# Attention with scores held in vector form: the far queries' maxima move from GpSimd to VectorE, two small steps move with them

## The chip, the cores and the metric

One core of a Trainium2 chip. The metric is the time of one execution on the device in microseconds; the kernel before took 3860.78 us in the median of three runs (3860.14 to 3863.77).

## The reference, cut to what matters

The program is a layer of two blocks: a state-space recurrence with a mixture of experts, and then attention with a feed-forward part. The change touches the second block alone. Its attention is over the 64 channels of a head, not over tokens: for each token and head, query channel i looks at key channels k up to i.

```python
Q = (x @ Wq + bq).reshape(b, s, H, C) * inv_sqrt_c      # H = 16 heads, C = 64 channels
K = (x @ Wk + bk).reshape(b, s, H, C)
V = (x @ Wv + bv).reshape(b, s, H, C)
scores = jnp.einsum('bshq,bshk->bshqk', Q, K)
mask = jnp.triu(jnp.ones((C, C), dtype=bool), 1)
scores = jnp.where(mask, -jnp.inf, scores)
w = jax.nn.softmax(scores, axis=-1)
attn = jnp.einsum('bshqk,bshk->bshq', w, V).reshape(b, s, HID)
x = x + (attn @ Wo + bo) + ffn(xn)                      # gate, up, silu, down
```

## The kernel before, in words

4096 tokens are worked off in 32 tiles of 128, a token to a partition. `attention_and_ffn` runs all five engines through the same list of 24 chunks per tile (`NCH`); each engine has its own loop, and semaphores alone tie them together. A tile's 64 query channels fall into a near half (0 to 31, `q[0]`, `m[0]`) and a far half (`q[1]`, `m[1]`). Chunks 0 to 7 are the near triangle (near queries, near keys), 8 to 15 the rectangle of far queries and near keys, 16 to 23 the far triangle; `unit_of(c)` says which half of the queries a chunk uses. A chunk of a triangle holds 256 to 2048 scores per token, a chunk of the rectangle 2048.

Per chunk c:

- VectorE multiplies queries with keys into a ring of six slots (`products`, line 1203 for the rectangle, 1204 for triangles), and three chunks later the exponentials with values into a ring of four (`times_v`, chunk c - 3). Keys and values come from the PSUM banks `kp` and `vp`, which ScalarE fills.
- GpSimd subtracts the row maxima `m` (line 1272).
- ScalarE takes the exponential (line 1356).
- TensorE adds up with transposes: `sum_den` of chunk c, then what `prepare` has for that chunk, then `sum_num` of chunk c - 1 (line 1514).

The maximum of q*k over the allowed keys needs no search through scores: VectorE scans the running maximum and minimum of the keys (`k_top`, `k_low`, lines 1420 and 1423, at chunks 8, 9, 12 and 13 of the tile before), and the maximum is relu(q) * k_top - relu(-q) * k_low. ScalarE writes relu(q) to `m[h]` and relu(-q) to `fall` (`keep_q`, line 1301 on). `maxima(t, h, step)` on GpSimd (line 1244 on) then does three operations over 512 elements: two multiplies with the turned keys, and the subtraction. For the near half of the next tile they stand behind chunks 21, 22 and 23; for the far half of the same tile behind chunks 2, 3 and 4.

ScalarE's extra work is hung on chunks too: `keep_q` of the far half behind exp 0, the copy of the near values to `vp` (`show_v`, line 1331) behind exp 1, that of the far values behind exp 17, the scanned keys' copies (`keep_k`, line 1297) behind exp 7 and exp 11, the reciprocal of the last tile's sums behind exp 2. On TensorE `prepare` (line 1553 on) places the projections: the far values at chunk 11, once the far keys have left the bank `work`.

The order is thus written out by hand, in tables such as these:

```python
MAXIMA_HERE, MAXIMA_NEXT = {2: 0, 3: 1, 4: 2}, {21: 0, 22: 1, 23: 2}
SHOW_V, SHOW_K_FAR, SHOW_K_NEXT = {1: 0, 17: 1}, 13, 21
SCAN = {8: (0, 0), 9: (0, 1), 12: (1, 0), 13: (1, 1)}
DIVIDE_PAST, DIVIDE_HERE = {5: 0, 6: 1, 7: 2}, {20: 0, 21: 1, 22: 2}
```

Of the kernel before, what the change touches and what calls it, by code (L numbers as in the profile page):

```python
# [6 lines left out]
ALU = mybir.AluOpType  # L7
# [21 lines left out]
H, C = 16, 64  # L29
# [1075 lines left out]
def attention_and_ffn(nc, k, io, scratch):  # L1105
    with ExitStack() as ctx:
# [23 lines left out]

        x2_in, y_out, padded = (a.sem(s) for s in ("x2_in", "y_out", "padded"))
        xT_in = [a.sem(f"xT_in{u}") for u in range(2)]
        work_done, k_out, q_out, v_out, up_out, scanned, max_step = (
            a.sem(s) for s in ("work_done", "k_out", "q_out", "v_out", "up_out", "scanned", "max_step"))
        kp_ready, vp_ready, mult_done, sub_done, exp_done, pv_done = (
            a.sem(s) for s in ("kp", "vp", "mult", "sub", "exp", "pv"))
        num_done, den_done, log_done, inv_ready, newton = (
# [15 lines left out]
        def count(t, c):  # L1153

            return t * NCH + (c + 1)
# [8 lines left out]
        def unit_of(c):  # L1164
            return 0 if c < NTRI else 1
# [14 lines left out]
                return view(slot(ring, c)[:], [[w, ROWS], [1, HALF]], PREFIX[c % 2])  # L1180
            return view(slot(ring, c)[:], [[w + H, ROWS], [1, triangle(c)[1]]], c % 2 * ROWS * H)

        def by_row(ap):

            return bass.AP(tensor=ap.tensor, offset=ap.offset, ap=[ap.ap[0], ap.ap[1], [H, RANGE], [1, H]])

# [13 lines left out]
        def multiply(out, other, keys, c):  # L1200

            if is_rect(c):
                return nc.vector.tensor_tensor(by_row(out), by_row(other), keys, ALU.mult)  # L1203
            return nc.vector.tensor_tensor(out, other, keys, ALU.mult)  # L1204

        def lead(ring, i):
# [3 lines left out]
        with nc.Block() as block:  # L1210
# [30 lines left out]

            @block.gpsimd
            def _(pool):
                def maxima(t, h, step):

                    n = t * 2 + h
                    turned = lambda x: view(x[:], [[1, RANGE], [C, H]], h * RANGE)
                    rows = lambda x: view(x[:], [[H, RANGE], [1, H]])
                    if step == 0:
                        pool.wait_ge(scanned, t * 4 + 4)  # L1250
                        pool.wait_ge(q_out, n + 1)
                        nc.gpsimd.tensor_tensor(rows(m[h]), turned(k_top), rows(m[h]), ALU.mult).then_inc(max_step, 1)
                    elif step == 1:
                        nc.gpsimd.tensor_tensor(rows(fall), turned(k_low), rows(fall), ALU.mult).then_inc(max_step, 1)
                    else:
                        pool.wait_ge(max_step, n * 3 + 2)
                        nc.gpsimd.tensor_tensor(m[h][:, 0:HALF], m[h][:, 0:HALF], fall[:], ALU.subtract
                                                ).then_inc(max_step, 1)

                def gated(t):  # L1260
                    pool.wait_ge(silu_done, t + 1)
                    nc.gpsimd.tensor_tensor(hid[:], hid[:], gu_sb[:, :, 1], ALU.mult).then_inc(hid_done, 1)

                MAXIMA_HERE, MAXIMA_NEXT = {2: 0, 3: 1, 4: 2}, {21: 0, 22: 1, 23: 2}
                GATED = 20

                def tile(t, u):
                    for c in range(NCH):
                        if c in (0, NTRI):
                            pool.wait_ge(max_step, t * 6 + (3 + 3 * unit_of(c)))  # L1270
                        pool.wait_ge(mult_done, count(t, c))
                        nc.gpsimd.tensor_tensor(part(s_slot, c), part(s_slot, c), by_query(m[unit_of(c)][:], c),  # L1272
                                                ALU.subtract).then_inc(sub_done, 1)
                        if c in MAXIMA_HERE:
                            maxima(t, 1, MAXIMA_HERE[c])
                        if c in MAXIMA_NEXT:
                            maxima(t + 1, 0, MAXIMA_NEXT[c])
                        if c == GATED:
                            gated(t)

                for x in (q[0], q[1], m[0], m[1]):
                    nc.gpsimd.memset(x[:, HALF:QL], 0.0).then_inc(padded, 1)
                for i in range(PV_RING):
                    nc.gpsimd.memset(lead(pv_slot, i), 0.0).then_inc(padded, 1)
                pool.wait_ge(padded, 4 + PV_RING)
                for step in range(3):
                    maxima(0, 0, step)
                tile_loop(pool, tile)

            @block.scalar  # L1290
            def _(act):
# [9 lines left out]
                def keep_q(t, h, use, bank=work):  # L1301

                    n = t * 2 + h
                    act.wait_ge(work_done, use)
                    past = (t - 1) * NCH + (NCH if h else NTRI)
                    wait(act, mult_done, past)
                    nc.scalar.copy(q[h][:, 0:HALF], bank[:])
                    wait(act, sub_done, past)
                    nc.scalar.activation(m[h][:, 0:HALF], bank[:], ACT.Relu)
                    wait(act, max_step, n * 3)  # L1310
                    nc.scalar.activation(fall[:], bank[:], ACT.Relu, scale=-1.0).then_inc(q_out, 1)

                def keep_v(n, use, bank=work):
# [30 lines left out]
                    wait(act, acc_done, t)  # L1344
                    nc.scalar.activation(hid[:], gu_sb[:, :, 0], ACT.Silu).then_inc(silu_done, 1)

                SHOW_V, SHOW_K_FAR, SHOW_K_NEXT = {1: 0, 17: 1}, 13, 21
                KEEP_Q1, KEEP_V1, KEEP_Q0, KEEP_V0 = 0, 13, 19, 22
                SUMS_PAST, SUMS_HERE = 2, 14
                KEEP_UP, SILU = {4: 0, 15: 1, 17: 2}, 18  # L1350
# [1 line left out]

                def tile(t, u):
                    for c in range(NCH):
                        act.wait_ge(sub_done, count(t, c))
                        nc.scalar.activation(part(s_slot, c), part(s_slot, c), ACT.Exp, scale=C ** -0.5  # L1356
                                             ).then_inc(exp_done, 1)
                        if c in SHOW_V:
                            show_v(t, SHOW_V[c])
                        if c == KEEP_Q1:  # L1360
                            keep_q(t, 1, t * NWORK + 5)
                        if c == SUMS_PAST and not first(t):
                            reciprocal(t - 1, 1)
                        if c == SUMS_HERE:
                            reciprocal(t, 0)
                        if c == KEEP_V1:
                            keep_v(t * 2 + 1, work_use(t, "V1"))
                        if c in KEEP_UP:
                            r = KEEP_UP[c]
                            keep_up(t, r, work_use(t, f"U{r}"))  # L1370
                        if c == SILU:
                            silu(t)
                        if c in KEEP_K:
                            keep_k(t + 1, 1 - u, KEEP_K[c])
                        if c == KEEP_Q0:
# [17 lines left out]
            def _(dve):  # L1393
# [19 lines left out]
                def scan(t, half, step, use, bank=work):  # L1413

                    flat = lambda x: x[:].rearrange("p h c -> p (h c)")
                    cols = slice(half * HALF, (half + 1) * HALF)
                    if step == 0:
                        dve.wait_ge(work_done, use)
                        wait(dve, max_step, t * 6)
                        v.tensor_tensor_scan(k_top[:, cols], flat(keep_max), bank[:], 0.0, ALU.add, ALU.max  # L1420
                                             ).then_inc(scanned, 1)
                    else:
                        v.tensor_tensor_scan(k_low[:, cols], flat(keep_min), bank[:], 0.0, ALU.add, ALU.min  # L1423
                                             ).then_inc(scanned, 1)

                def divide(t, h, step):

# [21 lines left out]

                SCAN = {8: (0, 0), 9: (0, 1), 12: (1, 0), 13: (1, 1)}  # L1450
                DIVIDE_PAST, DIVIDE_HERE = {5: 0, 6: 1, 7: 2}, {20: 0, 21: 1, 22: 2}
                OUTPUT = 14

                def tile(t, u):
                    for c in range(NCH):
                        products(t, c)
                        if c >= LAG:
                            times_v(t, c - LAG)
                        elif not first(t):
                            times_v(t - 1, NCH + c - LAG)  # L1460
# [25 lines left out]
            def _(pe):  # L1486
# [66 lines left out]
                def prepare(t, u, c):  # L1553
# [7 lines left out]
                    elif c == 8:  # L1561
                        pe.wait_ge(k_out, t * 2 + 3)
                        project(t + 1, 1 - u, 1, 1)
                    elif c == 11:
                        pe.wait_ge(k_out, t * 2 + 4)
                        project(t, u, 2, 1)
                    elif c == 13:
# [137 lines left out]
```

## Time and profile before

| what | value |
|---|---|
| runs | 3860.78 us median, 3860.14 to 3863.77 |
| profiled execution | 3862.61 us, its span 3860.9 us |
| TensorE busy, mean granted clock | 3495.7 us (91%), 0.968 |
| GpSimd busy | 3336.2 us (86%) |
| VectorE busy | 3242.6 us (84%) |
| ScalarE busy | 1971.3 us (51%) |
| chain that ended last | TensorE 53%, VectorE 13%, issue 8% |

Busy shares are means over all stages, and the attention stage is the last three quarters of the span. A row of the trace gives start, duration, engine, line, operation, the tiles that it writes and reads, and in brackets the engine's idle time before it and what ended it. TensorE's granted clock is a share of 2.4 GHz.

### The profile page before, as it was taken

What the parts mean: (1) busy time and instruction counts of PE and PEld (TensorE: products, weight loads), DVE (VectorE), ACT (ScalarE), POOL (GpSimd) and SP (SyncE); (2) the same over time, 40 slices, a digit from 0 to 9 for tenths busy, and PEclk for the clock granted to TensorE, in tenths of its full rate; (3) what the DMA queues carried; (4) which work ended last, traced back from release to release, by engine and by line L of the source; (5) the groups of instructions that cost most, each with busy time, mean ns of one, the idle gap of its engine ahead of it and who ended that gap; (6) DMA issues with size and microseconds to landing.
All of it is one profiled execution on the core that took longest, in us unless ns stands there. A gap on an engine that the chain in (4) does not pass through costs nothing.

```text
span 3860.9 us, 72041 instructions
## 1 busy us (share of the span) xinstructions
PE 3495.7 (91%) x25958; PEld 3085.0 (80%) x25958; DVE 3242.6 (84%) x3708; ACT 1971.3 (51%) x2535; POOL 3336.2 (86%) x1499
## 2 busy tenths in 40 slices
PE   5594999978899999999999999999999999999999
PEld 4243888866788888888888888888888888888888
DVE  8332666647899999999999998999999999999998
ACT  1010333335565555556656555655555566565565
POOL 1676565631999999999999999999999999999997
PEclk8697999989999999999999999999999999999999
DMA  9323566677000000000000000000000000000000
GB/s 379 133 103 121 177 190 198 192 245 272 4 5 5 5 5 5 5 5 7 5 5 9 5 5 5 5 5 5 5 5 6 5 7 5 8 5 5 5 5 5
DMA packets 110926, 210.08 MB, mean 54 GB/s; under 512 B 16643, under 2 KB 77315, under 8 KB 110598
## 3 DMA queue, kind: packets, MB, share of 16 engines
q1 hardware_dynamic: 84486, 141.70, 11.3%
q0 software_dynamic: 21504, 59.93, 4.1%
q8 instruction: 191, 3.13, 0.3%
q10 hardware_dynamic: 4608, 4.20, 0.3%
q14 instruction: 137, 1.12, 0.1%
HBM read 184.14 MB, written 107.74 MB: 76 GB/s over the span
## 4 chain that ended last, share of the span: by engine, by line
PE 53%; DVE 13%; issue 8%; ACT 1%; DVEq 0%; POOL 0%; DMA 0%; ACTq 0%; POOLq 0%
PE at_num L1514 20%; PE at_den L1514 18%; PE at_work L1492 8%; DVE at_s L1203 5%; PE at_work L1502 4%; DVE at_pv L1203 4%; PE at_misc L1540 2%; DVE at_k_low L1423 2%; PE at_misc L1546 1%; DVE at_k_top L1420 1%; DVE at_pv L1204 1%; ACT at_k_far L1297 0%; ACT at_s L1356 0%; DVEq L49 0%; DVEq L1407 0%
## 5 line engine op out<-in xcount | busy, mean ns | idle before, releaser
L1272 POOL TENSOR_TENSOR at_s<-at_s,at_m 128x2048 f32<-128x2048 f32 (+7 forms) x768 | 2511.6, 3305 | 23.3 <-DVE at_s L1203 15.2
L1356 ACT ACTIVATE at_s<-at_s 128x2048 f32<-128x2048 f32 (+7 forms) x768 | 1080.7, 1418 | 645.1 <-POOL at_s L1272 643.0
L1514 PE MATMUL at_den<-k_ident,at_s 128*128 128x128 f32 x9216 | 1136.1, 273 | 64.1 <-ACT at_s L1356 64.0
L1514 PE MATMUL at_num<-k_ident,at_pv 128*128 128x128 f32 x9216 | 1141.6, 274 | 0.6 <-DVE at_pv L1204 0.6
L1514 PEld LDWEIGHTS at_num<-k_ident,at_pv 128*128 128x128 f32 x9216 | 1047.7, 142 | 107.9 <-issue 97.4
L1514 PEld LDWEIGHTS at_den<-k_ident,at_s 128*128 128x128 f32 x9216 | 1037.9, 141 | 95.9 <-ACT at_s L1356 59.6
L1204 DVE TENSOR_TENSOR at_pv<-at_s,at_vp 128x2048 f32<-128x2048 f32 (+7 forms) x512 | 690.3, 1348 | 187.3 <-ACT at_vp L1331 165.2
L1204 DVE TENSOR_TENSOR at_s<-at_q,at_kp 128x2048 f32<-128x2048 f32 (+7 forms) x512 | 689.5, 1347 | 4.7 <-ACT at_kp L1326 3.3
L1203 DVE TENSOR_TENSOR at_pv<-at_s,at_vp 128x2048 f32<-128x2048 f32 x256 | 583.9, 2281 | 0.0
L1203 DVE TENSOR_TENSOR at_s<-at_q,at_kp 128x2048 f32<-128x2048 f32 x256 | 581.2, 2271 | 0.0
L1492 PE MATMUL at_work<-k_region,at_xT 128*128 128x512 f32 x776 | 379.7, 613 | 89.3 <-ACT at_k_far L1297 81.4
L693 POOL DMA_INDIRECT picked<-moe_yo,moe_row x256 | 270.6, 1057 | 182.4 <-DVE moe_row L787 123.7
L140 POOL DMA_INDIRECT slot_x<-s_xn,s_slot x192 | 191.8, 999 | 140.0 <-DMA slot_x<-k_region 76.2
L1492 PEld LDWEIGHTS at_work<-k_region,at_xT 128*128 128x128 f32 x776 | 134.1, 193 | 192.1 <-issue 94.8
L715 PE MATMUL moe_gu<-moe_xT,moe_w 128*128 128x128 f32 x2048 | 276.7, 278 | 6.1 <-DVE moe_xT L837 5.9
L715 PEld LDWEIGHTS moe_gu<-moe_xT,moe_w 128*128 128x128 f32 x2048 | 250.4, 193 | 15.6 <-DVE moe_xT L837 14.1
L754 ACT ACTIVATE moe_gate<-moe_gu 128x128 f32<-128x128 f32 x256 | 71.1, 278 | 294.3 <-PE moe_gu L715 294.3
L1502 PE MATMUL at_work<-at_xT,k_region 128*128 128x128 f32 x1536 | 187.2, 275 | 0.0
L831 DVE TENSOR_TENSOR moe_hid<-moe_gate,moe_gu 128x128 f32<-128x128 f32 x256 | 73.4, 287 | 132.5 <-ACT moe_gate L754 127.7
L1297 ACT COPY at_k_near<-at_work 128x256 f32<-128x256 f32 x65 | 24.2, 373 | 312.7 <-DVE at_k_low L1423 312.7
L1502 PEld LDWEIGHTS at_work<-at_xT,k_region 128*128 128x128 f32 x1536 | 179.1, 192 | 0.0
L706 PE MATMUL moe_tr<-k_ident,moe_x 128*128 128x128 f32 x512 | 100.6, 279 | 62.0 <-DMA moe_x<-slot_x 61.8
(240 smaller groups left out, 3365.4 us busy)
## 6 DMA issues: line engine op xcount, KB each, us to landing
moe_w<-experts SPq DMA_DIRECT2D x256, 384.0 KB
slot_x<-k_region SPq DMA_DIRECT2D x16, 2144.0 KB, 25.4
moe_x<-slot_x SPq DMA_DIRECT2D x256, 134.0 KB, 2.3
cmb_y<-picked SPq DMA_DIRECT2D x32, 768.0 KB, 8.4
at_xT<-xT SPq DMA_DIRECT2D x33, 128.0 KB, 2.0
e_x<-u SPq DMA_DIRECT2D x4, 1024.0 KB, 9.4
picked<-moe_yo,moe_row POOLq DMA_INDIRECT x256, 3.0
xT<-cmb_xT ACTq DMA_DIRECT2D x32, 128.0 KB, 6.1
```

The costliest lines, as they stand in the source:

```text
L140: nc.gpsimd.indirect_dma_start(scratch["slot_x"], bass.IndirectOffsetOnAxis(ap=k.slot[:, n, j:j + 1], axis=0), k.xn[:, n, :], None).then_i ...
L693: pool.indirect_dma_start(scratch["picked"], bass.IndirectOffsetOnAxis(ap=row[i % 2][:, j:j + 1], axis=0), yo[j][:], None).then_inc(y_out[ ...
L706: ins = nc.tensor.transpose(tr[j % 2][:, c, :], xr[:, j, c * P:(c + 1) * P], k.ident[:])
L715: ins = nc.tensor.matmul(gu[j % 2][:, s, :], w[j][:, (2 * s + c) * P:(2 * s + c + 1) * P], xT[j][:, c, :], start=(c == 0), stop=(c == DC - 1))
L1203: return nc.vector.tensor_tensor(by_row(out), by_row(other), keys, ALU.mult)
L1204: return nc.vector.tensor_tensor(out, other, keys, ALU.mult)
L1272: nc.gpsimd.tensor_tensor(part(s_slot, c), part(s_slot, c), by_query(m[unit_of(c)][:], c), ALU.subtract).then_inc(sub_done, 1)
L1356: nc.scalar.activation(part(s_slot, c), part(s_slot, c), ACT.Exp, scale=C ** -0.5).then_inc(exp_done, 1)
L1423: v.tensor_tensor_scan(k_low[:, cols], flat(keep_min), bank[:], 0.0, ALU.add, ALU.min).then_inc(scanned, 1)
L1492: ins = nc.tensor.matmul(bank[:], xT[u][:, c, :], wqkv[which][:, c, cols], start=(c == 0), stop=(c == DC - 1))
L1502: ins = nc.tensor.matmul(work[:, (2 * s + h) * P:(2 * s + h + 1) * P], w[:, c, tile * P:(tile + 1) * P], xT[u][:, c, :], start=(c == 0), s ...
L1514: ins = nc.tensor.matmul(dst[:, b * P:(b + 1) * P], buf[:, at:at + P], k.ident[:], start=(c in (0, NTRI) and x == 0 and b == 0), stop=Fals ...
```

## The change

GpSimd keeps the near half's three operations (`near_maxima`). The far half's go to VectorE as `far_maxima`: both multiplies right behind product 5, the subtraction right behind product 6. The semaphore `max_step` becomes `max_near` and `max_far`. ScalarE copies the near values to `vp` at the head of a tile, ahead of exp 0. TensorE projects the far values at chunk 12.

```diff
-                def maxima(t, h, step):
+                def near_maxima(t, step):
...
-                MAXIMA_HERE, MAXIMA_NEXT = {2: 0, 3: 1, 4: 2}, {21: 0, 22: 1, 23: 2}
+                MAXIMA_NEXT = {21: 0, 22: 1, 23: 2}
...
-                        if c in (0, NTRI):
-                            pool.wait_ge(max_step, t * 6 + (3 + 3 * unit_of(c)))
+                        if c == 0:
+                            pool.wait_ge(max_near, t * 3 + 3)
+                        if c == NTRI:
+                            pool.wait_ge(max_far, t * 3 + 3)
...
-                        if c in MAXIMA_HERE:
-                            maxima(t, 1, MAXIMA_HERE[c])
                         if c in MAXIMA_NEXT:
-                            maxima(t + 1, 0, MAXIMA_NEXT[c])
+                            near_maxima(t + 1, MAXIMA_NEXT[c])
...
-                    wait(act, max_step, n * 3)
+                    if h:
+                        act.wait_ge(max_near, t * 3 + 3)
+                    else:
+                        wait(act, max_far, t * 3)
                     nc.scalar.activation(fall[:], bank[:], ACT.Relu, scale=-1.0).then_inc(q_out, 1)
...
-                SHOW_V, SHOW_K_FAR, SHOW_K_NEXT = {1: 0, 17: 1}, 13, 21
+                SHOW_V_FAR, SHOW_K_FAR, SHOW_K_NEXT = 17, 13, 21
...
                     for c in range(NCH):
+                        if c == 0:
+                            show_v(t, 0)
                         act.wait_ge(sub_done, count(t, c))
...
-                        if c in SHOW_V:
-                            show_v(t, SHOW_V[c])
+                        if c == SHOW_V_FAR:
+                            show_v(t, 1)
...
+                def far_maxima(t, step):
+
+                    if step == 0:
+                        dve.wait_ge(q_out, t * 2 + 2)
+                        v.tensor_tensor(by_row(m[1]), by_head(k_top, 1), by_row(m[1]), ALU.mult).then_inc(max_far, 1)
+                        v.tensor_tensor(by_row(fall), by_head(k_low, 1), by_row(fall), ALU.mult).then_inc(max_far, 1)
+                    else:
+                        dve.wait_ge(max_far, t * 3 + 2)
+                        v.tensor_tensor(m[1][:, 0:HALF], m[1][:, 0:HALF], fall[:], ALU.subtract).then_inc(max_far, 1)
...
-                OUTPUT = 14
+                OUTPUT, FAR_MAXIMA = 14, {5: 0, 6: 1}
...
                         products(t, c)
+                        if c in FAR_MAXIMA:
+                            far_maxima(t, FAR_MAXIMA[c])
                         if c >= LAG:
...
-                    elif c == 11:
+                    elif c == 12:
                         pe.wait_ge(k_out, t * 2 + 4)
                         project(t, u, 2, 1)
```

VectorE, chunks 5 and 6 of a tile. Before (`at_s` are products, `at_pv` products with values, `at_den1` the division of the last tile):

```order
L1204 TENSOR_TENSOR at_s5<-at_q0,at_kp 128x4x320
L1204 TENSOR_TENSOR at_pv2<-at_s2,at_vp 128x4x384
L1431 TENSOR_TENSOR at_den1<-at_den1,at_inv 128x512
L1204 TENSOR_TENSOR at_s0<-at_q0,at_kp 128x4x128
L1204 TENSOR_TENSOR at_pv3<-at_s3,at_vp 128x4x192
```

Now:

```order
L1212 TENSOR_TENSOR at_s5<-at_q0,at_kp 128x4x320
L1443 TENSOR_TENSOR at_m1<-at_k_top,at_m1 128x512
L1444 TENSOR_TENSOR at_fall<-at_k_low,at_fall 128x512
L1212 TENSOR_TENSOR at_pv2<-at_s2,at_vp 128x4x384
L1454 TENSOR_TENSOR at_den1<-at_den1,at_inv 128x512
L1212 TENSOR_TENSOR at_s0<-at_q0,at_kp 128x4x128
L1447 TENSOR_TENSOR at_m1<-at_m1,at_fall 128x512
L1212 TENSOR_TENSOR at_pv3<-at_s3,at_vp 128x4x192
```

The three operations stand between product 5 and `times_v` 2, and between product 6 and `times_v` 3.

ScalarE, from the last exp of a tile to the third of the next. Before:

```order
L1356 ACTIVATE at_s5<-at_s5 128x4x192
L1356 ACTIVATE at_s0<-at_s0 128x4x512
L1307 COPY at_q1<-at_work 128x512
L1309 ACTIVATE at_m1<-at_work 128x512
L1311 ACTIVATE at_fall<-at_work 128x512
L1356 ACTIVATE at_s1<-at_s1 128x4x64
L1331 COPY at_vp<-at_v 128x512
L1356 ACTIVATE at_s2<-at_s2 128x4x384
```

Now:

```order
L1368 ACTIVATE at_s5<-at_s5 128x4x192
L1341 COPY at_vp<-at_v 128x512
L1368 ACTIVATE at_s0<-at_s0 128x4x512
L1314 COPY at_q1<-at_work 128x512
L1316 ACTIVATE at_m1<-at_work 128x512
L1321 ACTIVATE at_fall<-at_work 128x512
L1368 ACTIVATE at_s1<-at_s1 128x4x64
L1368 ACTIVATE at_s2<-at_s2 128x4x384
```

The copy to `vp` moved from behind exp 1 to ahead of exp 0.

TensorE, chunks 11 to 13 (`at_work` with `at_xT1` as the input is the projection of the far values). Before:

```order
L1514 MATMUL at_den1<-k_ident,at_s5 128x128 x16
L1492 MATMUL at_work<-k_region,at_xT1 128x512 x2
L1514 MATMUL at_num1<-k_ident,at_pv2 128x128 x16
L1514 MATMUL at_den1<-k_ident,at_s0 128x128 x16
L1514 MATMUL at_num1<-k_ident,at_pv3 128x128 x16
```

Now:

```order
L1539 MATMUL at_den1<-k_ident,at_s5 128x128 x16
L1539 MATMUL at_num1<-k_ident,at_pv2 128x128 x16
L1539 MATMUL at_den1<-k_ident,at_s0 128x128 x16
L1517 MATMUL at_work<-k_region,at_xT1 128x512 x2
L1539 MATMUL at_num1<-k_ident,at_pv3 128x128 x16
```

The projection moved behind `sum_num` 10 and `sum_den` 12.

## Rows read from the trace of the kernel before

**Rows 1.** Timeline of SyncE's queue: output stores of tiles 0 and 30.

```profile
1111.43 0.34 SPq L1229 DMA_DIRECT2D out<-at_out_sb  x1
...
3806.91 0.35 SPq L1229 DMA_DIRECT2D out<-at_out_sb  x1
```

**Rows 2.** Windows, two tiles: length; busy PE, PEld, DVE, ACT, POOL; clock; DMA share, GB/s.

```profile
2100.30:2191.28 90.98, 86.80 (x691) 79.22 (x691) 84.37 (x60) 52.99 (x54) 88.58 (x32) 1.00 0.02 5
2191.28:2280.55 89.27, 85.08 (x679) 77.51 (x678) 84.07 (x60) 53.00 (x54) 88.55 (x32) 1.00 0.02 6
```

**Rows 3.** Window behind TensorE's wait for the far keys, in one tile.

```profile
2096.20:2099.40 3.20, 3.20 (x8) 1.70 (x9) 3.20 (x2) 3.20 (x2) 2.74 (x2) 0.69 0.00 0
```

**Rows 4.** Timeline of TensorE: the far values' projection.

```profile
2276.42 1.98 PE L1492 MATMUL at_work<-k_region,at_xT 128*128 128x512 f32 x4 [2.62 <-ACT at_k_far L1297]
```

**Rows 5.** Waits of VectorE from 1990 to 3790 us (20 tiles): sum, times, longest.

```profile
DVE at_pv L1204 <- ACT at_vp L1331: 105.4, 20, 5.4
```

**Rows 6.** Timeline of VectorE in one tile: `times_v` 23 and 0, product 5, `times_v` 2, product 14.

```profile
2227.37 0.95 DVE L1204 TENSOR_TENSOR at_pv<-at_s,at_vp 128x768 f32<-128x768 f32 x1
...
2234.39 2.29 DVE L1204 TENSOR_TENSOR at_pv<-at_s,at_vp 128x2048 f32<-128x2048 f32 x1 [5.20 <-ACT at_vp L1331]
...
2238.05 1.48 DVE L1204 TENSOR_TENSOR at_s<-at_q,at_kp 128x1280 f32<-128x1280 f32 x1
2239.45 1.75 DVE L1204 TENSOR_TENSOR at_pv<-at_s,at_vp 128x1536 f32<-128x1536 f32 x1
...
2275.61 2.26 DVE L1203 TENSOR_TENSOR at_s<-at_q,at_kp 128x2048 f32<-128x2048 f32 x1
```

**Rows 7.** Timeline of ScalarE in the same tile: exp 0, the copy to `vp`.

```profile
2229.90 1.91 ACT L1356 ACTIVATE at_s<-at_s 128x2048 f32<-128x2048 f32 x1 [5.12 <-POOL at_s L1272]
...
2233.69 0.61 ACT L1331 COPY at_vp<-at_v 128x512 f32<-128x512 f32 x1
```

**Rows 8.** Timeline of GpSimd: chunks 14 on, 0 to 2, far maxima, next 14.

```profile
2188.66 26.56 POOL L1272 TENSOR_TENSOR at_s<-at_s,at_m 128x2048 f32<-128x2048 f32 x7 [0.70 <-DVE at_s L1203]
...
2225.31 8.66 POOL L1272 TENSOR_TENSOR at_s<-at_s,at_m 128x2048 f32<-128x2048 f32 x3 [0.17 <-DVE at_s L1204]
2233.91 1.56 POOL L1252 TENSOR_TENSOR at_m<-at_k_top,at_m 128x512 f32<-128x512 f32 x1
...
2277.95 13.89 POOL L1272 TENSOR_TENSOR at_s<-at_s,at_m 128x2048 f32<-128x2048 f32 x3 [0.32 <-DVE at_s L1203]
```

**Rows 9.** Groups of GpSimd by shape, 1990 to 3790 us: busy, mean ns.

```profile
L1272 POOL TENSOR_TENSOR at_s<-at_s,at_m 128x1280 f32<-128x1280 f32 x40 | 117.8, 2944 | 0.0
L1272 POOL TENSOR_TENSOR at_s<-at_s,at_m 128x1024 f32<-128x1024 f32 x40 | 96.0, 2399 | 0.0
L1272 POOL TENSOR_TENSOR at_s<-at_s,at_m 128x768 f32<-128x768 f32 x40 | 73.5, 1837 | 0.0
L1252 POOL TENSOR_TENSOR at_m<-at_k_top,at_m 128x512 f32<-128x512 f32 x40 | 62.5, 1563 | 9.6 <-ACT at_fall L1311 8.4
...
L1272 POOL TENSOR_TENSOR at_s<-at_s,at_m 128x512 f32<-128x512 f32 x40 | 51.7, 1293 | 0.0
```

**Rows 10.** A group of VectorE in the routing stage, both inputs in SBUF.

```profile
L321 DVE TENSOR_TENSOR rt_cmpa<-rt_cmpa,rt_cmpb 128x512 f32<-128x512 f32 x4 | 2.8, 692 | 0.1
```

**Rows 11.** Timeline of GpSimd in the stage before attention.

```profile
875.49 0.23 POOL L928 TENSOR_SCALAR cmb_rstd<-cmb_mv 128x4 f32<-128x4 f32 x1 [21.93 <-DVE cmb_mv L992]
...
886.81 2.23 POOL L928 TENSOR_SCALAR cmb_rstd<-cmb_mv 128x4 f32<-128x4 f32 x1 [9.96 <-DVE cmb_mv L992]
```

**Rows 12.** Timeline of VectorE at the second of these.

```profile
886.67 2.28 DVE L954 TENSOR_TENSOR k_region<-k_region,cmb_last 128x2048 f32<-128x2048 f32 x1
```

**Rows 13.** Timeline of GpSimd in the routing stage.

```profile
12.33 1.67 POOL L220 TENSOR_TENSOR rt_rstd<-rt_rstd,k_minus_half 128x8 f32<-128x8 f32 x1
...
17.02 1.94 POOL L220 TENSOR_TENSOR rt_rstd<-rt_rstd,k_minus_half 128x8 f32<-128x8 f32 x1
```

**Rows 14.** Timeline of VectorE at the second of these.

```profile
16.46 2.65 DVE L304 TENSOR_SCALAR s_xn<-e_x,rt_mv,rt_rstd 128x256 f32<-128x256 f32 x8
```

More of the change, by code:

```diff
@@ L1132, in attention_and_ffn @@
         xT_in = [a.sem(f"xT_in{u}") for u in range(2)]
-        work_done, k_out, q_out, v_out, up_out, scanned, max_step = (
-            a.sem(s) for s in ("work_done", "k_out", "q_out", "v_out", "up_out", "scanned", "max_step"))
+        work_done, k_out, q_out, v_out, up_out, scanned, max_near, max_far = (
+            a.sem(s) for s in ("work_done", "k_out", "q_out", "v_out", "up_out", "scanned", "max_near", "max_far"))
         kp_ready, vp_ready, mult_done, sub_done, exp_done, pv_done = (
@@ L1181, in part, with by_head, by_row, in_rows @@
             return view(slot(ring, c)[:], [[w + H, ROWS], [1, triangle(c)[1]]], c % 2 * ROWS * H)
-        def by_row(ap):
+        def by_head(x, h):
+            return view(x[:], [[1, RANGE], [C, H]], h * RANGE)
+        def by_row(x):
+            return view(x[:], [[H, RANGE], [1, H]])
+        def in_rows(ap):
             return bass.AP(tensor=ap.tensor, offset=ap.offset, ap=[ap.ap[0], ap.ap[1], [H, RANGE], [1, H]])
@@ L1202, in multiply @@
             if is_rect(c):
-                return nc.vector.tensor_tensor(by_row(out), by_row(other), keys, ALU.mult)
+                return nc.vector.tensor_tensor(in_rows(out), in_rows(other), keys, ALU.mult)
             return nc.vector.tensor_tensor(out, other, keys, ALU.mult)
@@ L1243, in _ @@
             def _(pool):
-                def maxima(t, h, step):
-                    n = t * 2 + h
-                    turned = lambda x: view(x[:], [[1, RANGE], [C, H]], h * RANGE)
-                    rows = lambda x: view(x[:], [[H, RANGE], [1, H]])
+                def near_maxima(t, step):
                     if step == 0:
                         pool.wait_ge(scanned, t * 4 + 4)
-                        pool.wait_ge(q_out, n + 1)
-                        nc.gpsimd.tensor_tensor(rows(m[h]), turned(k_top), rows(m[h]), ALU.mult).then_inc(max_step, 1)
+                        pool.wait_ge(q_out, t * 2 + 1)
+                        nc.gpsimd.tensor_tensor(by_row(m[0]), by_head(k_top, 0), by_row(m[0]), ALU.mult
+                                                ).then_inc(max_near, 1)
                     elif step == 1:
-                        nc.gpsimd.tensor_tensor(rows(fall), turned(k_low), rows(fall), ALU.mult).then_inc(max_step, 1)
-                    else:
-                        pool.wait_ge(max_step, n * 3 + 2)
-                        nc.gpsimd.tensor_tensor(m[h][:, 0:HALF], m[h][:, 0:HALF], fall[:], ALU.subtract
-                                                ).then_inc(max_step, 1)
+                        nc.gpsimd.tensor_tensor(by_row(fall), by_head(k_low, 0), by_row(fall), ALU.mult
+                                                ).then_inc(max_near, 1)
+                    else:
+                        pool.wait_ge(max_near, t * 3 + 2)
+                        nc.gpsimd.tensor_tensor(m[0][:, 0:HALF], m[0][:, 0:HALF], fall[:], ALU.subtract
+                                                ).then_inc(max_near, 1)
                 def gated(t):
@@ L1286, in _ @@
                 for step in range(3):
-                    maxima(0, 0, step)
+                    near_maxima(0, step)
                 tile_loop(pool, tile)
@@ L1418, in scan @@
                         dve.wait_ge(work_done, use)
-                        wait(dve, max_step, t * 6)
+                        wait(dve, max_near, t * 3)
+                        wait(dve, max_far, t * 3)
                         v.tensor_tensor_scan(k_top[:, cols], flat(keep_max), bank[:], 0.0, ALU.add, ALU.max
```

## The prediction

> **What bounds the kernel now.** I read the outputs on SyncE's queue first, since they mark the tiles. Tile 0's result leaves at 1111.43 us and tile 30's at 3806.91 us [rows 1]: 30 tiles in 2695.5 us, 89.85 us each. The attention stage is therefore some 75% of the run, and a change inside its tile counts 32 times.
>
> Next the windows over single tiles. A usual tile lasts 89.27 us, about every third one 90.98 us [rows 2]. In both GpSimd is busy for 88.6 us, VectorE for some 84, TensorE for 85 to 87. Three engines lie within 5 us of one another, so no busy share settles what the change does; the order of the waits must. The 1.7 us between the two kinds of tile are a clock matter: behind a 2.6 us wait for the far keys [rows 4] the granted clock over the next 3.2 us was 0.69 of 2.4 GHz in one tile, so partly at the 1.2 GHz level [rows 3], while the mean of the usual tile is 1.00.
>
> The waits then show where VectorE's missing 5 us go: 105.4 us in 20 waits for `vp`, the values' copy in PSUM, always at the first near product of a tile [rows 5].
>
> The timelines of one usual tile give the loop that sets its length. GpSimd starts its subtraction of chunk 14 at 2188.66 (it had waited 0.70 us for VectorE's product 14) and again at 2277.95, 89.29 us later, behind VectorE's product 14 of 2275.61 [rows 6, 8]. Between them:
> 1. GpSimd alone, from 2188.66 to its subtraction of chunk 0 at 2225.31: 36.65 us [rows 8].
> 2. Chunk 0: subtraction, then ScalarE's exp from 2229.90, which lasts 1.91 us, then `keep_q` for the far queries, exp of chunk 1, and only then the copy to `vp` at 2233.69 [rows 7]. VectorE's `times_v` 0 starts at 2234.39 after 5.20 us of idling [rows 6]. From 2225.31 that is 9.08 us.
> 3. VectorE without a gap from 2234.39 to product 14, and the subtraction behind it at 2277.95: 43.56 us.
>
> GpSimd's own work in the stretch of 2 and 3 fills it nearly to the brim, which is why its idle time is so small; both loops are nearly tight.
>
> **The change part by part.**
>
> *Near values first.* The copy to `vp` moves ahead of exp 0. It must wait for `times_v` 23 of the tile before, which ends at 2228.32 [rows 6]; the copy takes 0.6 us, so it ends near 2229.0, before exp 0 could start at 2229.90. It costs nothing there. `times_v` 0 then waits for exp 0 alone: 2229.90 + 1.91 + 0.09 (from the end of the copy, 2233.69 + 0.61, to `times_v` 0 there were 0.09 us) = 2231.90 instead of 2234.39. **Minus 2.49 us** in step 2. Exp 0 itself cannot come earlier, since it hangs on GpSimd's 36.65 us, which hold the near maxima and the `gated` product and which nothing here alters.
>
> *Maxima off GpSimd.* Three operations per tile go, the multiplies at 1.56 us each [rows 9]. They all lie in steps 2 and 3, where GpSimd ends up waiting for product 14 anyway. The removal gives nothing beyond letting VectorE's gain count.
>
> *Maxima on VectorE.* Three 128x512 operations. The same form with both inputs in SBUF took 692 ns [rows 10]; a neighbour on VectorE starts 0.08 us before the one in front has ended (2239.45 against 2238.05 + 1.48, [rows 6]), so 0.61 us each, **plus 1.8 us** in step 3, where VectorE has no gap. The turned read of `k_top` has no row on VectorE. On GpSimd it makes 1.56 us of what the contiguous 512-wide subtraction does in 1.29; that bound would be 2.2 us instead of 1.8. I keep 1.8, since products with other strides cost VectorE nothing (2.29 and 2.26 us for 2048 elements in lines 1204 and 1203, [rows 6]). The wait for `q_out` costs nothing: ScalarE has `fall` written before its copy of 2233.69 [rows 7], and VectorE comes at 2236.96. Behind the three operations on VectorE stand `times_v` 2, the divisions and all later products, so what delays them delays the whole of step 3.
>
> *Whether VectorE can start them at once.* These would be VectorE's first operations of the stage with both inputs in SBUF: elsewhere one input is `kp`, `vp`, `den`, `num`, `work` or `misc`, in PSUM. No row of the attention stage prices this beside GpSimd. The nearest rows lie in the stage before. GpSimd's tiny `cmb_rstd` operation takes 0.23 us at 875.49, but 2.23 us at 886.81 [rows 11], where VectorE runs a 2.28 us `tensor_tensor` of two SBUF inputs from 886.67 on [rows 12]: GpSimd ended 0.09 us behind it. So the two exclude each other, and the later one waits for the whole of the earlier. That is VectorE first. Here GpSimd would be first. For that order the rows only show short reads: GpSimd's 1.94 us `rt_rstd` operation (1.67 us undisturbed, [rows 13]) amid eight VectorE operations that go on at 2.65 us for all eight [rows 14]. It reads 8 elements per partition, a subtraction reads a thousand and more, so this says little about a hold. It does show that GpSimd gets in between two neighbouring VectorE operations: it lost 0.27 us, not 2.65.
>
> The lower end is thus no wait at all. The upper end: VectorE comes at 2238.05 - 2.49 + 1.40 = 2236.96. GpSimd, rid of its own operation at 2233.91 [rows 8], does chunk 3 there (1.84 us) and chunk 4 (2.40 us) until about 2238.1 [rows 9]. The first multiply waits 1.1 us. Chunk 5's subtraction (2.94 us), ready since 2237.04, gets in ahead of the second multiply. With 0.1 us for handing over twice, **4.2 us** are lost. The subtraction `m - fall` then follows product 6 directly while GpSimd has nothing before that product ends, so it should wait for nothing; if it lost that race it would wait for chunk 6, 1.3 us more. I take 4.2, because the only row that has a long read of two inputs shows the other engine waiting for all of it, and nothing in it speaks for a difference by who is first.
>
> The Trainium skill, page "SBUF — State Buffer", section "Who interferes with whom", states that a VectorE instruction with two SBUF inputs contends with a GpSimd instruction that reads SBUF, and that whichever issues first holds the shared pair for its whole instruction. By that rule the sum is the one with 4.2 us. The trace agrees for VectorE first (2.23 us for 0.23); no row here shows the other order.
>
> *Far values a chunk later.* TensorE now runs two transposed sums ahead of the projection. The second needs exp 12, which ScalarE starts only behind the same far keys, so TensorE reaches `sum_num` 11 at the same moment as before; but its wait of 2.62 us [rows 4] falls into two shorter ones, with `sum_num` 10 between. ScalarE's copy of the far values comes later and lies under its wait for product 15, ahead of which it has nothing else to do. Zero, except that the clock fell only behind 2.6 us waits; I take it that the dips end.
>
> **Sum.** 36.65 + (9.08 - 2.49) + (43.56 + 1.8 + 4.2) = 92.8 us per tile, against 89.85 in the mean: 2.95 x 32 = 94 us more. The profiled execution took 3862.6 us (span 3860.9); that gives 3957. The median of the runs, 3860.8, is 1.8 us lower: **3955 us**.
>
> **The rivals.**
> - *VectorE need not wait for GpSimd.* Then 88.6 us per tile, 1.25 less than the mean: 40 us faster, 3821 us, or 3839 if the clock dips stay (1.7 us in every third tile, 18 us in all). For it: no row shows VectorE held by GpSimd, and eight operations ran on beside `rt_rstd`. Against it: the hold of 2.23 us [rows 11, 12]. The point that decides is the mean duration of the two multiplies. The Trainium skill, page "GPSIMD Engine Reference", section "Key points", advises VectorE for elementwise work as about twice as fast; by that alone this case would be the result, and the trace agrees on the speed (1.56 against 0.69 us, [rows 9, 10]).
> - *VectorE waits once.* Both multiplies run together behind chunk 4: 1.1 us lost, 89.7 us per tile, 5 us faster, about 3856: no change. Against it: GpSimd got in between two operations before [rows 13, 14].
> - *The third operation waits too, or the early copy of V is itself late.* 94.1 us per tile, about 3997. It would take chunk 6's subtraction to start ahead of an operation that follows product 6 without a gap.
>
> **Chances.** 0.2% (8 us) is about what a measurement of this kernel can tell from no change. Full wait 0.50, no wait 0.35, one wait 0.09, the worse case 0.06. So slower 0.56, same 0.09, faster 0.35. The range must take in both signs: from 3815 (no wait, no dip, some us for unread latencies) to 3985 (full wait with dips, 3973, and the turned read, 12 us). The likeliest case alone spans 3930 to 3985.
>
> **What would show it.** Right: the two multiplies on VectorE with means near 1.8 and 3.6 us instead of 0.69, the third near 0.7; `vp` gone from VectorE's waits, its wait for exp 0 near 2.7 us a tile; GpSimd idle some 8 us a tile; tiles of one length near 92.8. Wrong: all three at 0.69 us and tiles near 88.6. If the tile is long with multiplies at 0.69 us, my loop is wrong, and another wait has taken over.

## The result, and the profile after

The changed kernel took 3960.59 us in the median of eight runs (3957.18 to 3965.75), the kernel before 3860.99 beside it (3860.14 to 3868.03). The ratio is 1.0254, interval [1.0243, 1.0265]: 2.5% slower, where 3955 us had been forecast.

The profiled execution took 3961.87 us, its span 3960.1. Read first, as before, the outputs on SyncE's queue, of tiles 0 and 30 [against rows 1].

```profile
1120.88 0.34 SPq L1237 DMA_DIRECT2D out<-at_out_sb  x1
...
3907.82 0.36 SPq L1237 DMA_DIRECT2D out<-at_out_sb  x1
```

30 tiles in 2786.94 us are 92.90 us each, against 89.85. The window over one tile stands against [rows 2] (length; busy PE, PEld, DVE, ACT, POOL; clock; DMA share, GB/s), and behind it is one over the stretch in which the granted clock was lowest.

```profile
2235.75:2328.58 92.83, 88.19 (x678) 79.60 (x677) 90.21 (x63) 53.05 (x54) 85.45 (x29) 0.96 0.02 5
2306.00:2312.00 6.00, 5.20 (x19) 4.17 (x20) 6.00 (x4) 3.03 (x3) 6.00 (x3) 0.50 0.00 0
```

VectorE is now busy for 90.2 of 92.8 us, and GpSimd, which gave three operations away, for 85.5 instead of 88.6. Every tile is of this length, and in every tile the granted clock falls: here it was 0.50, the 1.2 GHz level, for 6 us, and in the tiles around it for some 3 to 7 us. It falls behind a wait of TensorE for exp 8:

```profile
2306.80 3.67 PE L1539 MATMUL at_den<-k_ident,at_s 128*128 128x128 f32 x16 [3.04 <-ACT at_s L1368]
```

Next the waits of VectorE from 1990 to 3890 us (sum, times, longest), against [rows 5]. The wait for `vp` is gone; the one for exp 0 took its place, 2.65 us a tile instead of 5.27.

```profile
DVE at_pv L1212 <- ACT at_s L1368: 55.7, 21, 2.7
```

The timeline of VectorE in one tile, from `times_v` 0 to `times_v` 2 and then the third far operation, against [rows 6]:

```profile
2276.28 2.29 DVE L1212 TENSOR_TENSOR at_pv<-at_s,at_vp 128x2048 f32<-128x2048 f32 x1 [2.62 <-ACT at_s L1368]
...
2279.94 1.48 DVE L1212 TENSOR_TENSOR at_s<-at_q,at_kp 128x1280 f32<-128x1280 f32 x1
2281.34 2.04 DVE L1443 TENSOR_TENSOR at_m<-at_k_top,at_m 128x512 f32<-128x512 f32 x1
2283.31 3.65 DVE L1444 TENSOR_TENSOR at_fall<-at_k_low,at_fall 128x512 f32<-128x512 f32 x1
2286.89 1.73 DVE L1212 TENSOR_TENSOR at_pv<-at_s,at_vp 128x1536 f32<-128x1536 f32 x1
...
2289.75 0.67 DVE L1447 TENSOR_TENSOR at_m<-at_m,at_fall 128x512 f32<-128x512 f32 x1
2290.35 0.93 DVE L1212 TENSOR_TENSOR at_pv<-at_s,at_vp 128x768 f32<-128x768 f32 x1
```

The two multiplies hold 5.55 us of VectorE (2281.34 to 2286.89), the third operation 0.60. Their idle time is nil: an engine that is held by another one shows it as a long instruction, not as a wait. Over 21 tiles the groups say the same (busy, mean ns, idle):

```profile
L1444 DVE TENSOR_TENSOR at_fall<-at_k_low,at_fall 128x512 f32<-128x512 f32 x21 | 77.0, 3666 | 0.0
L1443 DVE TENSOR_TENSOR at_m<-at_k_top,at_m 128x512 f32<-128x512 f32 x21 | 43.1, 2053 | 0.0
L1447 DVE TENSOR_TENSOR at_m<-at_m,at_fall 128x512 f32<-128x512 f32 x21 | 14.2, 678 | 0.0
```

On GpSimd, the timeline gives the loop once more, against [rows 8], with the subtraction of chunk 5 that ran beside the multiplies:

```profile
2233.13 26.54 POOL L1281 TENSOR_TENSOR at_s<-at_s,at_m 128x2048 f32<-128x2048 f32 x7 [0.80 <-DVE at_s L1211]
...
2269.73 16.39 POOL L1281 TENSOR_TENSOR at_s<-at_s,at_m 128x2048 f32<-128x2048 f32 x6 [0.17 <-DVE at_s L1212]
...
2282.49 3.63 POOL L1281 TENSOR_TENSOR at_s<-at_s,at_m 128x1280 f32<-128x1280 f32 x1
2289.90 1.66 POOL L1281 TENSOR_TENSOR at_s<-at_s,at_m 128x512 f32<-128x512 f32 x1 [3.78 <-DVE at_s L1212]
...
2325.97 4.59 POOL L1281 TENSOR_TENSOR at_s<-at_s,at_m 128x2048 f32<-128x2048 f32 x1 [0.79 <-DVE at_s L1211]
```

From one chunk 14 to the next are 92.84 us. In the forecast's three steps: 36.60 to chunk 0, 6.55 to `times_v` 0 of 2276.28, and 49.69 from there to the next chunk 14; 36.65, 6.59 and 49.56 had been worked out. GpSimd starts chunk 5 at 2282.49, between the two multiplies' starts, and both engines lose: 3.63 us for a subtraction that took 2.94 [rows 9], 3.65 for a multiply.

### The profile page after: what moved, and what is told of

Read it like the earlier page. It is cut to its first block, busy times and chain, and to the rows that moved or that the text cites. A ratio compares the mean times of both kernels' runs of the same rounds, so it can differ in the third digit from the quotient of the medians.

```text
span 3960.1 us, 72006 instructions
## 1 busy us (share of the span) xinstructions
PE 3553.2 (90%) x25958; PEld 3123.4 (79%) x25958; DVE 3436.7 (87%) x3804; ACT 1974.5 (50%) x2535; POOL 3239.3 (82%) x1403
## 4 chain that ended last, share of the span: by engine, by line
POOL 35%; PE 17%; issue 15%; DVE 6%; ACT 1%; POOLq 0%; DVEq 0%; DMA 0%; ACTq 0%
POOL at_s L1281 34%; PE at_den L1539 6%; PE at_num L1539 6%; PE at_work L1517 3%; DVE at_s L1211 1%; DVE at_pv L1212 1%; DVE at_pv L1211 1%; PE at_work L1527 1%; ACT at_s L1368 1%; POOL at_m L1264 1%; PE at_misc L1565 1%; DVE at_k_low L1436 1%; DVE at_m L1443 0%; DVE at_k_top L1433 0%; POOL at_fall L1260 0%
## 5 line engine op out<-in xcount | busy, mean ns | idle before, releaser
L1281 POOL TENSOR_TENSOR at_s<-at_s,at_m 128x2048 f32<-128x2048 f32 (+7 forms) x768 | 2546.8, 3347 | 230.2 <-DVE at_s L1212 199.0
L1539 PE MATMUL at_den<-k_ident,at_s 128*128 128x128 f32 x9216 | 1179.6, 280 | 134.7 <-ACT at_s L1368 133.3
L1539 PEld LDWEIGHTS at_den<-k_ident,at_s 128*128 128x128 f32 x9216 | 1074.9, 145 | 172.4 <-ACT at_s L1368 133.9
L1539 PEld LDWEIGHTS at_num<-k_ident,at_pv 128*128 128x128 f32 x9216 | 1034.2, 141 | 170.9 <-issue 87.1
L1517 PE MATMUL at_work<-k_region,at_xT 128*128 128x512 f32 x776 | 388.8, 626 | 7.7 <-DMA at_xT<-xT 7.7
L1517 PEld LDWEIGHTS at_work<-k_region,at_xT 128*128 128x128 f32 x776 | 144.2, 207 | 113.3 <-issue 105.1
```

The source lines that it names most:

```text
L1517: ins = nc.tensor.matmul(bank[:], xT[u][:, c, :], wqkv[which][:, c, cols], start=(c == 0), stop=(c == DC - 1))
L1539: ins = nc.tensor.matmul(dst[:, b * P:(b + 1) * P], buf[:, at:at + P], k.ident[:], start=(c in (0, NTRI) and x == 0 and b == 0), stop=Fals ...
```

## Experiments

The theory: GpSimd's running subtraction and a VectorE operation with both inputs in SBUF exclude each other, so the multiplies wait, and that wait is what the change costs. The rivals: the turned read of the scanned keys is what is slow, or one of the two small moves. Each edit is on the changed kernel, where nothing else is said.

### A chunk later

```diff
-                OUTPUT, FAR_MAXIMA = 14, {5: 0, 6: 1}
+                OUTPUT, FAR_MAXIMA = 14, {6: 0, 7: 1}
```

> The far maxima stand one chunk later on VectorE: the multiplies behind product 6, the subtraction behind product 7. Theory (each multiply waits for the GpSimd subtraction that is running or has got in ahead of it): the first again waits for the rest of a subtraction and stays near 2.05 us, the second waits for chunk 6 (1.29 us alone) instead of chunk 5 (2.94 us) and falls from 3.66 to about 2.05 us; the tile from 92.9 to about 91.3 us, the time from 3960 to about 3909 us. Rival (the operations themselves are slow on VectorE, whatever runs beside them): 2.06 and 3.67 us and 3960 us stay.

3908.83 us, ratio to the kernel before 1.0132 [1.011, 1.0154], tiles of 91.26 us. The groups of VectorE first:

```profile
L1444 DVE TENSOR_TENSOR at_fall<-at_k_low,at_fall 128x512 f32<-128x512 f32 x19 | 38.2, 2012 | 0.0
L1443 DVE TENSOR_TENSOR at_m<-at_k_top,at_m 128x512 f32<-128x512 f32 x19 | 23.9, 1258 | 0.0
```

Then the timelines of one tile, VectorE's three rows and GpSimd's subtraction beside them:

```profile
2071.21 0.70 DVE L1454 TENSOR_TENSOR at_den<-at_den,at_inv 128x512 f32<-128x512 f32 x1 [0.74 <-ACT at_inv L1350]
2072.41 1.24 DVE L1443 TENSOR_TENSOR at_m<-at_k_top,at_m 128x512 f32<-128x512 f32 x1
2073.57 2.02 DVE L1444 TENSOR_TENSOR at_fall<-at_k_low,at_fall 128x512 f32<-128x512 f32 x1
...
2072.74 2.01 POOL L1281 TENSOR_TENSOR at_s<-at_s,at_m 128x512 f32<-128x512 f32 x1
```

Same instructions, same data: the second multiply costs 2.01 instead of 3.67 us, because the subtraction beside it has 512 elements instead of 1280. A slow read by itself would have stayed as it was. The first was expected at 2.05 and came at 1.26: VectorE now waits 0.74 us for the reciprocal ahead of the division, and arrives when GpSimd's running subtraction is nearly over. That the time came out as forecast (3909) is thus partly luck: the 0.79 us that the first multiply takes less stand against 0.74 us of a wait that had not been foreseen.

### One multiply instead of two

`m[1]` and `fall` share one buffer, `k_top` and `k_low` another, and one instruction does both halves.

```diff
...
-                        v.tensor_tensor(by_row(m[1]), by_head(k_top, 1), by_row(m[1]), ALU.mult).then_inc(max_far, 1)
-                        v.tensor_tensor(by_row(fall), by_head(k_low, 1), by_row(fall), ALU.mult).then_inc(max_far, 1)
+                        both = view(mf[:], [[QL, 2], [H, RANGE], [1, H]])
+                        turned = view(k_both[:], [[H * C, 2], [1, RANGE], [C, H]], RANGE)
+                        v.tensor_tensor(both, turned, both, ALU.mult).then_inc(max_far, 2)
```

> Both far multiplies become one VectorE instruction of 128x1024 elements, at the same place and on the same data. Theory (a wait per instruction for the running subtraction, and GpSimd gets in between two of them): one wait of 1.35 us and 1.22 us of work, near 2.6 us in all instead of 5.55, the tile near 89.9 us, the time near 3864 us, which is no change against the kernel before. Rival (the two engines share a rate, so the elements are read some four times slower): near 5.5 us, and 3960 us.

3879.33 us, ratio 1.0054 [1.0035, 1.0073], tiles of 90.25. Its group:

```profile
L1447 DVE TENSOR_TENSOR at_mf<-at_k_both,at_mf 128x1024 f32<-128x1024 f32 x19 | 56.8, 2988 | 0.0
```

With no gap for GpSimd to get into, 5.55 us become 2.99: the second, longer wait is gone and the first is left. It is 0.39 us more than expected, the first sign that the turned read costs something, and the version stays 0.5% slower than the kernel before, where no change had been expected.

### The far queries read from PSUM

The multiplies take the projected queries from the bank `work` and clip them on the way, so that one input of each lies in PSUM. ScalarE's two relu copies of the far half are left out, the subtraction becomes an addition, and TensorE's next projection into `work` waits for the multiplies.

```diff
...
-                        v.tensor_tensor(by_row(m[1]), by_head(k_top, 1), by_row(m[1]), ALU.mult).then_inc(max_far, 1)
-                        v.tensor_tensor(by_row(fall), by_head(k_low, 1), by_row(fall), ALU.mult).then_inc(max_far, 1)
+                        v.scalar_tensor_tensor(out=by_row(m[1]), in0=by_row(work), scalar=0.0, in1=by_head(k_top, 1),
+                                               op0=ALU.max, op1=ALU.mult).then_inc(max_far, 1)
+                        v.scalar_tensor_tensor(out=by_row(fall), in0=by_row(work), scalar=0.0, in1=by_head(k_low, 1),
+                                               op0=ALU.min, op1=ALU.mult).then_inc(max_far, 1)
...
```

> The far multiplies take the raw far queries from the PSUM bank where the projection left them, with the relu as the first operation of the same instruction, so that each has one input in SBUF; ScalarE no longer writes the two relu copies of the far half, and TensorE waits for the multiplies before it reuses the bank. Theory (only two inputs in SBUF wait for GpSimd): both multiplies near 0.69 us in spite of the turned read, the tile near 88.6 us, the time near 3822 us, about 1% faster than the kernel before. Rival 1 (the turned read or the place is slow): multiplies near 2 and 3.7 us, 3960 us. Rival 2 (the bank is now held too long and TensorE becomes the bound): multiplies at 0.69 us, but a wait of TensorE for them and a tile above 89 us.

3846.32 us, ratio 0.996 [0.9946, 0.9974], tiles of 89.32. The groups of VectorE, and GpSimd's subtractions of 1280 elements:

```profile
L1445 DVE SCALAR_TENSOR_TENSOR at_m<-at_work,at_k_top 128x512 f32<-128x512 f32 x19 | 20.4, 1075 | 0.0
L1447 DVE SCALAR_TENSOR_TENSOR at_fall<-at_work,at_k_low 128x512 f32<-128x512 f32 x19 | 20.2, 1065 | 0.0
...
L1281 POOL TENSOR_TENSOR at_s<-at_s,at_m 128x1280 f32<-128x1280 f32 x39 | 115.2, 2954 | 0.0
```

In the changed kernel that GpSimd group has a mean of 3.31 us (the held one and an unheld one per tile); here it is 2.95, the figure of before [rows 9]. At the multiplies neither engine holds the other any more, and both last the same 1.07 us. The operation changed together with the place of its input; but products, which are TENSOR_TENSOR like the held multiplies and have one input in PSUM, are not held either: 1.48 us in the changed kernel at 2279.94, beside a subtraction, as in the kernel before [rows 6]. So it is both of VectorE's inputs in SBUF that bring the hold, and it was 0.98 us of the first multiply (2.05 less 1.07) and 2.60 of the second (3.67 less 1.07). But 0.69 had been expected, and 1.07 stays; hence 89.32 us and 3846 where 88.6 and 3822 had been worked out.

### The scanned keys turned once

On top of the last one: behind exp 13 ScalarE copies `k_top` and `k_low`, once per tile, into buffers in the queries' order, and the multiplies of both engines read these straight.

```diff
+                def turn(t):
+                    act.wait_ge(scanned, t * 4 + 4)
...
+                    for x, y in ((k_top, t_top), (k_low, t_low)):
+                        nc.scalar.copy(view(y[:], [[H, C], [1, H]]), view(x[:], [[1, C], [C, H]])).then_inc(turned, 1)
...
-            return view(x[:], [[1, RANGE], [C, H]], h * RANGE)
+            return view(x[:], [[H, RANGE], [1, H]], h * HALF)
```

> On top of the version that multiplies from the projection's bank: ScalarE copies the scanned maxima and minima once per tile into turned order, behind exp 13, and all multiplies, on VectorE and on GpSimd, read in order. Theory (the 0.38 us by which the far multiplies exceed 0.69 us there is the turned read): the far multiplies fall from 1.07 to near 0.69 us, the near ones on GpSimd from 1.56 to near 1.29 us; both lie on the loop, so the tile falls from 89.3 to near 88.0 us and the time from 3846 to near 3804 us. Rival (the 0.38 us are the price of the first input from PSUM in this place): 1.07 us stays, and only GpSimd's 0.5 us are won, near 3830 us. If ScalarE's two copies last over 3 us together, they push the far values and the time does not fall.

3810.88 us, ratio 0.9867 [0.9852, 0.9882], tiles of 88.13. Groups of VectorE, of GpSimd's near half and of ScalarE's copies:

```profile
L1456 DVE SCALAR_TENSOR_TENSOR at_m<-at_work,at_t_top 128x512 f32<-128x512 f32 x20 | 13.7, 684 | 0.0
L1458 DVE SCALAR_TENSOR_TENSOR at_fall<-at_work,at_t_low 128x512 f32<-128x512 f32 x20 | 13.6, 681 | 0.0
...
L1259 POOL TENSOR_TENSOR at_m<-at_t_top,at_m 128x512 f32<-128x512 f32 x20 | 25.8, 1288 | 1.6
...
L1315 ACT COPY at_t_top<-at_k_top 128x1024 f32<-128x1024 f32 x31 | 63.0, 2034 | 0.0
```

The turned read costs VectorE 0.39 us in 512 elements and GpSimd 0.28. On ScalarE the two copies take 2.03 and 2.08 us. Over 3 us together were expected to keep the time from falling; it fell all the same, as ScalarE is busy for only 1109 of 1760 us and the copies lie beside other work. This is the fastest version of the study: 1.3% under the kernel before, with the far maxima on VectorE, where the change had put them.

### The near values' copy where it was

```diff
-                        if c == 0:
-                            show_v(t, 0)
                         act.wait_ge(sub_done, count(t, c))
...
+                        if c == 1:
+                            show_v(t, 0)
```

> The changed kernel with the copy of the near values back behind exp 1. Theory (the loop from GpSimd's chunk 14 through exp 0 to VectorE's first product with values sets the tile): the copy is some 2.4 us later and all of it is on the path, the tile near 95.3 us, the time near 4037 us. Rival (with the holds on VectorE the early copy no longer matters): 3960 us.

4025.25 us, ratio 1.0424 [1.0407, 1.0442], tiles of 95.10: without the early copy the change would be 2.2 us a tile worse. VectorE's waits show the old one back:

```profile
DVE at_pv L1212 <- ACT at_vp L1341: 99.4, 19, 5.3
```

### The near values' copy alone

The kernel before, with this one move:

```diff
-                SHOW_V, SHOW_K_FAR, SHOW_K_NEXT = {1: 0, 17: 1}, 13, 21
+                SHOW_V, SHOW_K_FAR, SHOW_K_NEXT = {17: 1}, 13, 21
...
+                        if c == 0:
+                            show_v(t, 0)
                         act.wait_ge(sub_done, count(t, c))
```

> The kernel before with nothing but the early copy of the near values. Theory (both loops of the kernel before are nearly tight, GpSimd's own work being 88.6 us per tile): VectorE comes 2.5 us earlier but GpSimd cannot follow; the tile falls only to between 88.7 and 89.3 us, the time to between 3825 and 3845 us, and GpSimd's idle time goes below 0.3 us a tile. Rival (VectorE's wait for the values alone sets the tile): minus 2.49 us a tile, near 3781 us.

3829.01 us, ratio 0.9912 [0.9898, 0.9925], tiles of 88.82. The same move that is worth 2.2 us in the changed kernel gives 1.03 here, because GpSimd, which still has all six maxima operations, is then the floor. Some half of the 1.03 us is the end of most of the long tiles: the usual tile goes from 89.27 us [rows 2] to 88.82 in the mean. GpSimd is busy for 1753.28 of 1760 us:

```profile
1990.00:3750.00 1760.00, 1695.60 (x13398) 1538.73 (x13399) 1669.94 (x1173) 1055.46 (x1074) 1753.28 (x617) 1.00 0.02 6
```

### The far values' projection alone, and not at all

The kernel before with the projection at chunk 12, and then, by the reverse of this edit, the changed kernel with it at chunk 11:

```diff
-                    elif c == 11:
+                    elif c == 12:
```

> The kernel before with nothing but the far values' projection at chunk 12. Theory (the second sum ahead of it waits for the same keys, so TensorE gets no further, but its wait of 2.6 us is split): 0 us a tile from the order, and the clock dips in every third tile end, so the tile is 89.3 us throughout and the time near 3843 us. Rival (dips stay or move): within 4 us of the kernel before.

3846.15 us, ratio 0.9954 [0.994, 0.9967], tiles of 89.31 throughout. No wait of TensorE exceeds 1.7 us now (sum, times, longest, 1990 to 3750 us), where it was 2.62 [rows 4], the mean granted clock of that stretch is 1.00, and the tiles of 90.98 us [rows 2] are gone (waits, then the window over that stretch):

```profile
PE at_den L1514 <- ACT at_s L1356: 62.3, 39, 1.7
PE at_num L1514 <- DVE at_pv L1203: 16.2, 20, 0.8
...
1990.00:3750.00 1760.00, 1681.27 (x13322) 1526.15 (x13321) 1656.19 (x1161) 1047.66 (x1066) 1744.93 (x610) 1.00 0.02 6
```

> The changed kernel with the far values' projection back at chunk 11. Theory (this part adds nothing to the path): the tile stays at 92.9 us and the time within 8 us of 3960. Rival (it is what keeps the clock up or the far values in time): tiles of two lengths, over 8 us more.

3959.85 us, ratio 1.0249 [1.0235, 1.0263], tiles of 92.94. In the changed kernel the place of the projection makes no difference that these runs can tell.

### Both small moves without the maxima

The kernel before with the early copy and the later projection; the far maxima stay on GpSimd. The diffs are those of the two single moves above.

> The kernel before with the early copy of the near values and the far values at chunk 12, the far maxima staying on GpSimd. Theory: GpSimd's own work sets the tile, 88.6 us plus a few tenths of waits, and the clock dips are gone, so 88.7 us a tile and near 3824 us; the move of the maxima to VectorE alone then accounts for 4.2 us a tile, or 136 us, of the changed kernel. Rival (the two parts get in each other's way): not faster than the early copy alone, 3829 us or more.

3828.13 us, ratio 0.991 [0.9894, 0.9927], tiles of 88.76. GpSimd is again the floor, busy for 1754.9 of 1760 us. The second move adds nothing that can be told from zero to the first (3829.01); both end long tiles, and that can be won only once. Against this kernel the move of the maxima alone costs 92.90 - 88.76 = 4.14 us a tile, 132 us in all.

## Why the prediction was right, and where it was not

- **The sign and the cause.** The hold forecast is there: multiplies of 2.05 and 3.67 us for the 1.8 and 3.6 expected, and the third at 0.68 without a wait. A chunk later the second one shrinks with the subtraction beside it; with one input in PSUM both holds go; as one instruction the second goes. That GpSimd gets in between the two is seen in its start at 2282.49, ahead of the second multiply's. The rows from which the forecast took this [rows 13, 14] could not show it, since those VectorE operations read one tensor each, beside columns of scalars, and with one input in SBUF no hold was found here; on this point the forecast was right without good grounds. The Trainium skill, page "SBUF — State Buffer", section "SBUF: two separate sides", says that whichever of the two starts first gets the port pair that they share for its whole instruction, and the other is blocked. The trace agrees: the kernel before showed that only with VectorE first; the runs now show it with GpSimd first, up to 2.60 us of hold behind a subtraction of 2.94.
- **The early copy.** Step 2 was to lose 2.49 us and lost 2.53 (9.08 to 6.55); taken back, it costs 2.2 a tile. The wait for exp 0 came at 2.65 for 2.7.
- **"I keep 1.8".** Wrong. The turned read of `k_top` was taken as free, because products with other strides were. It costs 0.39 us in each multiply, so the three operations alone take 2.6 us (1.0, 1.0 and 0.6 from start to start). The bound from GpSimd's turned read, 2.2, was too low as well. The 1.56 against 0.69 us that stood for the rival without a wait compared a turned read with a straight one; like for like it is 1.56 against 1.07, and 1.29 against 0.68.
- **"4.2 us are lost".** Too high. The holds are 0.98 + 2.60 = 3.6 us. The forecast counted the whole of chunk 5's subtraction, 2.94 us, and hand-overs on top; measured, the multiply loses some 0.35 us less than the subtraction lasts alone, and 0.35 less than 1.29 in the run a chunk later (0.94). The two errors, 0.8 too little and 0.6 too much, nearly cancel: 6.0 forecast for the three operations, 5.55 + 0.60 = 6.15 measured. That the step came out at 49.69 for 49.56 is in part luck.
- **"I take it that the dips end".** On the kernel before they do, with the projection moved alone. In the changed kernel the granted clock falls in every tile, behind a wait of 3.04 us for exp 8, some 20 us after the far multiplies. What makes exp 8 late was not traced; it fits that with the multiplies from PSUM, which are not held, no wait of TensorE exceeds 1.7 us and the clock of 1990 to 3750 us is 1.00. The projection gives the same time there at chunk 11 as at 12, so this part of the sum did come out at zero. The tiles are of one length, as forecast, though every one has the dip. That the dip costs nothing is read from VectorE, whose 90.21 us of work and 2.62 us of waiting for exp 0 fill the tile of 92.83; and in eleven tiles in a row the dip lasts between some 3 and 7 us, while their lengths stay between 92.83 and 92.94.
- **What the sum had not seen.** The gain of the early copy was counted only together with the maxima off GpSimd. Alone it already gives 32 us, so GpSimd's three operations were worth less to the tile than the step on them says: at 88.76 us its own work is the floor, and the forecast for a change without holds, 88.6, lay barely under it. Nor had it seen that GpSimd would be held in its turn: it idles 7.4 us a tile (92.83 less 85.45) where some 8 were forecast, as two of its subtractions take 0.69 and 0.37 us longer.
- **The chances.** The rivals without a wait, at 0.35, and with one, at 0.09, did not happen to this change; but both exist, one edit away, at 89.32 us (inputs in PSUM, turned read paid) and at 90.25 us (one instruction) for the 88.6 and 89.7 worked out.

## What to carry to other kernels

Before work moves between GpSimd and VectorE, look where the inputs of each instruction lie: an operation of VectorE with both inputs in SBUF, put beside a GpSimd that is nearly always busy, is priced at its own time plus what is left of the GpSimd instruction (some 0.35 us less here), once for each gap that lets GpSimd in between. Reading one input from PSUM removed the hold of the multiplies altogether, and joining two of them into one cut their time from 5.55 to 2.99 us.

With its operands elsewhere, the same work on VectorE went from 2.5% slower to 1.3% faster than before, but that is not all owed to its place. The kernel with both small moves and the far maxima on GpSimd took 3828.13 us; with them on VectorE, one input in PSUM, it was 3846.32. Only the turned keys brought 3810.88, and they would help GpSimd as well: four multiplies at 0.28 us less are 1.1 us a tile, on the engine that is the floor there, which is an estimate from these rows. That version was not run, so it is not shown that VectorE is the better place for the far maxima. A move is weighed against the best version without it, not only against the kernel before.

## What the runs showed of the hardware that was not expected

- A held instruction shows no idle time. It is recorded as long from its start: 3.65 us for a multiply of 1.07. The mean duration by shape, beside the same shape in a run without the neighbour, finds it.
- The hold goes both ways at once: while GpSimd's subtraction held the second multiply, it had itself been held by the first (3.63 us for 2.94), and the third operation cost chunk 6's subtraction 0.37 us (1.66 for 1.29).
- Reading 16 elements in steps of 256 bytes costs: 1.07 for 0.68 us on VectorE and 1.56 for 1.29 on GpSimd (512 elements, fp32), and ScalarE took 2.03 us for a turned copy of 1024, against 1.06 for an exp of 1024 in order.
- A dip of TensorE's clock to 0.50, for some 3 to 7 us in every tile, stands in a kernel whose length it does not set; the mean clock of 0.955, lower than the 0.968 of before, would have made a wrong culprit.
